# Seven tiles of a layer gathered row by row from SyncE, and comparisons that read PSUM

### What is the reference?

```
def gt_layer(x, src, dst, ntype, etype, Wk, Wq, Wv, Wa, pri, Watt, Wmsg, skip, g, b):
    k, q, v = (typed_linear(x, ntype, W).reshape(n, H, HS) for W in (Wk, Wq, Wv))
    k_j, q_i, v_j = (k[src], q[dst], v[src])
    kw = rel_apply(k_j, etype, Watt)
    a = (kw * q_i).sum(-1) * pri[:, etype].T / SQRT_D
    amax = jax.ops.segment_max(a, dst, num_segments=n)
    ex = jnp.exp(a - amax[dst])
    den = jax.ops.segment_sum(ex, dst, num_segments=n)
    alpha = ex / (den[dst] + 1e-16)
    m = rel_apply(v_j, etype, Wmsg)
    agg = jax.ops.segment_sum(alpha[..., None] * m, dst, num_segments=n)
    out = silu(typed_linear(agg.reshape(n, HID), ntype, Wa))
    ...
```

### Which lines change?

Seven tiles of a layer (`FAR`), each the last of its batch, are no longer gathered by GpSimd. SyncE fetches their rows one by one, 1 KB each, 16 in a batch (32 in two of them), into a buffer `far`, and copies a full buffer into the tile's place. The offsets of queries and rows stand as bytes in two further partitions of the table `window_starts_sb`, 32 words a batch, so that one register load serves both. Their loads and multiplications are added to `edge_tables`. There the row numbers of the comparisons are copied to PSUM and read from it, and the wait of x's gathers for the count is gone.

```
-        row_of = sb("e_row_of", [P, P, G], BF16)
+        row_sb = sb("e_row_of", [P, P, G], BF16)
...
+        row_ps = st.enter_context(nc.psum_tensor("e_row_ps", [P, P * G // 2], F32))
+        row_of = row_ps[:, :].bitcast(BF16).rearrange("p (r g) -> p r g", g=G)
...
+                then(v.tensor_copy(row_sb[:, :, :], c["row"][:, :].rearrange("p (r o) -> p r o", o=1).to_broadcast([P, P, G])))
+                v.tensor_copy(row_ps[:, :], row_sb[:, :, :].rearrange("p r g -> p (r g)").bitcast(F32)).then_inc(s["row_ps"], 1)
...
+                dve.wait_ge(s["bytes_in"], 16 * (2 + len(FAR_RUNS)))
+                for row in SP_ROWS:
+                    offsets = tab["w0"][row:row + 1, :].rearrange("o (b k) -> o b k", k=2 * NB)
+                    v.tensor_scalar(offsets[:, :, 0:NB], offsets[:, :, 0:NB], float(4 * D), None, ALU.mult).then_inc(s["bytes"], 1)
+                    v.tensor_scalar(offsets[:, :, NB:2 * NB], offsets[:, :, NB:2 * NB], float(8 * D), None, ALU.mult).then_inc(s["bytes"], 1)
                 dve.wait_ge(s["pe"], 6)
...
                 for i in range(TT):
-                    if i >= AHEAD:
-                        pool.wait_ge(s["counted"], i - AHEAD + 1)
                     g.indirect_dma_start(out=tab["x"][:, i, :], ...
...
+                def offsets(slot, first_word, words):
+                    row, at = SP_ROWS[slot * 2 // B], slot % (B // 2) * 2 * NB
+                    sp.reg_load(regs[first_word:words], tab["w0"][row:row + 1, at + first_word:at + words])
+
+                def far_rows(record):
+                    for k in range(FAR_ROWS):
+                        j, p = (record * FAR_ROWS + k) // P, (record * FAR_ROWS + k) % P
+                        if p == 0 and j >= 2:
+                            sp.wait_ge(s["far_put"], 16 * (j - 1))
+                        key = sp.snap(regs[NB + k], min_val=0, max_val=8 * D * (N * R - 1))
+                        sp.dma_start(far[j % 2][p:p + 1, :].bitcast(U8), kv_bytes[bass.ds(key, 8 * D)].rearrange("(o w) -> o w", o=1)).then_inc(far_in[j % 2], 16)
+
+                def far_tile(b):
+                    if b in FAR_OF:
+                        j = FAR_OF.index(b)
+                        sp.wait_ge(far_in[j % 2], 16 * P * (j // 2 + 1))
+                        sp.wait_ge(s["sums"], GROUP[b - U] + FAR_TILE // FOUR + 1)
+                        sp.dma_start(rows[b % U][:, FAR_TILE, :], far[j % 2][:, :]).then_inc(s["far_put"], 16)
...
                     if b >= 2:
                         sp.wait_ge(s["spread"], GROUP[b - 1])
+                    if b >= 1:
+                        far_tile(b - 1)
+                    offsets(b, 0, NB + FAR_ROWS if FAR_RECORDS[b] else SIZES[b])
                     for g in range(SIZES[b]):
-                        w = windows(sp, regs, b, g)
-                        sp.dma_start(qw[b % 2][:, g, :], scratch["q"][bass.ds(w, P), :]).then_inc(q_in[b % 2], 16)
+                        w = sp.snap(regs[g], min_val=0, max_val=4 * D * N)
+                        sp.dma_start(qw[b % 2][:, g, :].bitcast(U8), q_bytes[bass.ds(w, 4 * D * P)].rearrange("(p w) -> p w", p=P)).then_inc(q_in[b % 2], 16)
                     if b + 1 < BATCHES:
                         sp.wait_ge(s["hot_t"], b + 1)
                         ranks(b + 1)
+                    for n, record in enumerate(FAR_RECORDS[b]):
+                        if n:
+                            offsets(FAR_SLOT[record], NB, NB + FAR_ROWS)
+                        far_rows(record)
...
+                        if b in FAR_OF and g == FAR_TILE:
+                            continue
                         at = FIRST[b] + g
                         g_.indirect_dma_start(out=rows[b % U][:, g, :], ...
...
+                    if k == FAR_TILE // FOUR and b in FAR_OF:
+                        dve.wait_ge(s["far_put"], 16 * (FAR_OF.index(b) + 1))
```

More of the change, by code:

```diff
@@ L21 @@
 I32 = mybir.dt.int32
+U8 = mybir.dt.uint8
 ALU = mybir.AluOpType
@@ L483, in edge_tables @@
         ROUNDS = B // HOTS
-        AHEAD = 10
         hot_lo = [sb(f"e_hot_lo{u}", [P, P, G], BF16) for u in range(HOTS)]
@@ L496, in edge_tables @@
         ps_h = st.enter_context(nc.psum_tensor("e_ps_h", [P, NT], F32))
-        ps_s = st.enter_context(nc.psum_tensor("e_ps_s", [P, 256], F32))
-        ps_slot = st.enter_context(nc.psum_tensor("e_ps_slot", [P, 512], F32))
+        ps_s = st.enter_context(nc.psum_tensor("e_ps_s", [P, 512], F32))
+        ps_slot = ps_s[:, 256:512]
+        row_ps = st.enter_context(nc.psum_tensor("e_row_ps", [P, P * G // 2], F32))
+        row_of = row_ps[:, :].bitcast(BF16).rearrange("p (r g) -> p r g", g=G)
         LOADS = 2
@@ L518, in _ @@
                 sp.wait_ge(s["stored"], 112)
-                sp.dma_start(tab["w0"][:, :], scratch["w0"].rearrange("(p w) -> p w", p=1)).then_inc(s["rows_in"], 16)
+                sp.dma_start(tab["w0"][0:1, :], scratch["w0"].rearrange("(p w) -> p w", p=1)).then_inc(s["rows_in"], 16)
                 for to, of in ((tab["new"], scratch["new"]), (tab["pass"], scratch["pas"])):
@@ L524, in _ @@
                     sp.dma_start(tab["ranks"][g * H:(g + 1) * H, :, :], rank_d[g].to_broadcast([H, B, P])).then_inc(s["lrb_in"], 16)
+                for row in (0, 1):
+                    half = slice(row * B // 2, (row + 1) * B // 2)
+                    to = tab["w0"][SP_ROWS[row]:SP_ROWS[row] + 1, :].rearrange("o (b k) -> o b k", k=2 * NB)
+                    sp.dma_start(to[:, :, 0:NB], scratch["w0"].rearrange("(o b s) -> o b s", o=1, s=NB)[:, half, :]).then_inc(s["bytes_in"], 16)
+                for record, count, slot in FAR_RUNS:
+                    j, at = record * FAR_ROWS // P, record * FAR_ROWS % P
+                    tile_at = (FIRST[FAR_OF[j]] + FAR_TILE) * P + at
+                    to = tab["w0"][SP_ROWS[slot * 2 // B]:SP_ROWS[slot * 2 // B] + 1, :].rearrange("o (b k) -> o b k", k=2 * NB)
+                    slot %= B // 2
+                    sp.dma_start(to[:, slot:slot + count, NB:2 * NB],
+                                 edge_key[tile_at:tile_at + count * FAR_ROWS].rearrange("(o b k) -> o b k", o=1, k=FAR_ROWS)).then_inc(s["bytes_in"], 16)
                 sp.wait_ge(s["rows_in"], 48)
@@ L565, in _ @@
                 did(v.tensor_scalar(trash[:, :], c["row"][:, 0:TT], float(P), float(NP), ALU.mult, ALU.add))
-                then(v.tensor_copy(row_of[:, :, :], c["row"][:, :].rearrange("p (r o) -> p r o", o=1).to_broadcast([P, P, G])))
+                then(v.tensor_copy(row_sb[:, :, :], c["row"][:, :].rearrange("p (r o) -> p r o", o=1).to_broadcast([P, P, G])))
+                v.tensor_copy(row_ps[:, :], row_sb[:, :, :].rearrange("p r g -> p (r g)").bitcast(F32)).then_inc(s["row_ps"], 1)
                 dve.wait_ge(s["pe"], 2)
@@ L572, in _ @@
                 dve.wait_ge(s["lows"], 1)
+                dve.wait_ge(s["row_ps"], 1)
                 def hots(b, u, i):
@@ L1158 @@
 GROUP = tuple(sum(len(fours) for fours in FOURS[:b]) for b in range(BATCHES + 1))
+SP_ROWS = (32, 64)
+FAR = 7
+FAR_TILE = G - 1
+FAR_ROWS = NB
+FAR_TWICE = (10, 20)
+RECORDS = FAR * P // FAR_ROWS
+FAR_RECORDS = []
+for b in range(BATCHES):
+    done = FAR_RECORDS[-1][-1] + 1 if b > 1 else 0
+    FAR_RECORDS.append(tuple(range(done, min(RECORDS, done + 1 + (b in FAR_TWICE)))) if b > 0 else ())
+FAR_OF = tuple(min(b for b in range(1, BATCHES) if FAR_RECORDS[b] and (FAR_RECORDS[b][-1] + 1) * FAR_ROWS >= (j + 1) * P) for j in range(FAR))
+SPARE = [0, BATCHES - 1]
+FAR_SLOT = {}
+for b in range(BATCHES):
+    for n, record in enumerate(FAR_RECORDS[b]):
+        FAR_SLOT[record] = SPARE.pop(0) if n else b
+assert len(FAR_SLOT) == RECORDS and FAR_OF[-1] < BATCHES - 1
+FAR_RUNS = []
+for record in range(RECORDS):
+    starts = FAR_RUNS and FAR_RUNS[-1]
+    if starts and record * FAR_ROWS % P and FAR_SLOT[record] == starts[2] + starts[1] and FAR_SLOT[record] != B // 2:
+        FAR_RUNS[-1] = (starts[0], starts[1] + 1, starts[2])
+    else:
+        FAR_RUNS.append((record, 1, FAR_SLOT[record]))
 UNTIL = tuple(FIRST[b] + four[-1] + 1 for b in range(BATCHES) for four in FOURS[b])
@@ L1176, in edge_stage @@
         rows = [sb(f"rows{j}", [P, G, 2 * D]) for j in range(U)]
+        far = [sb(f"far{u}", [P, 2 * D]) for u in range(2)]
         qw = [sb(f"qw{u}", [P, G, D]) for u in range(2)]
@@ L1209, in loaded @@
         def loaded(b, late):
-            return 16 * sum(max(n - EARLY, 0) if late else min(n, EARLY) for n in SIZES[b % U:b + 1:U])
+            return 16 * sum(max(SIZES[n] - (n in FAR_OF) - EARLY, 0) if late else min(SIZES[n], EARLY) for n in range(b % U, b + 1, U))
         def windows(engine, regs, b, g):
@@ L1222, in _ @@
                 spent.clear(sp)
-                regs = [sp.alloc_register(f"sp_window{l}_{k}") for k in range(G)]
+                regs = [sp.alloc_register(f"sp_offset{l}_{k}") for k in range(2 * NB)]
+                far_in = [s[f"far_in{u}"] for u in range(2)]
```

(6 more changed lines are left out.)

### What did one profiled run look like?

How to read it: one execution, slowest core, us unless ns; L and a number is a source line. 1 busy time by engine, 2 the same in 40 slices (tenths; PEclk the granted TensorE clock), 3 DMA queues, 4 the chain that set the end, 5 groups by cost and what they waited for, 6 DMA issues and landing times. The chain is left out here.

```text
span 2775.2 us, 49116 instructions
## 1 busy us (share of the span) xinstructions
PE 1630.5 (59%) x11035; PEld 1430.3 (52%) x11035; DVE 2357.1 (85%) x5622; ACT 1295.4 (47%) x4592; POOL 1942.8 (70%) x2030
## 2 busy tenths in 40 slices
PE   2967646555555555555577645656555555565466
PEld 1955445555555555555455445555555555555344
DVE  7977679899888888898587788988999888988588
ACT  1037614444444444444577624444444444444455
POOL 2726677777777777777377677777777777777276
PEclk6579967777777777878698867777778787877655
DMA  5549886666666666665277776666666666665311
GB/s 121 88 169 357 307 233 187 185 186 185 186 185 185 185 185 184 184 183 162 77 287 275 276 217 185 185 185 186 185 186 185 186 185 186 185 185 157 124 47 37
DMA packets 385670, 511.70 MB, mean 184 GB/s; under 512 B 74886, under 2 KB 297788, under 8 KB 372885
## 3 DMA queue, kind: packets, MB, share of 16 engines
q0 software_dynamic: 101952, 328.62, 38.6%
q1 hardware_dynamic: 274328, 178.19, 21.5%
q10 hardware_dynamic: 9104, 1.86, 0.4%
HBM read 381.42 MB, written 142.96 MB: 189 GB/s over the span
## 5 line engine op out<-in xcount | busy, mean ns | idle before, releaser
L1253 POOL DMA_INDIRECT g_rows<-node_kv,edge_key_sb x1564 | 1479.4, 946 | 482.8 <-issue 442.7
L1431 ACT ACTIVATE acc<-g_ps_sum 128x127 f32 x1564 | 413.4, 264 | 848.4 <-DVE g_gained L1365 717.3
L1435 ACT ACTIVATE acc<-acc,g_gained,g_scale x1564 | 600.0, 384 | 2.2 <-issue 1.2
L1492 PE MATMUL g_ps_q<-g_qw,g_hot_t 128*128 128x128 f32 x3128 | 544.9, 327 | 84.1 <-DMA g_qw<-node_q 49.5
L1481 PE MATMUL g_ps_sum<-g_hot,g_rows 128*128 128x128 f32 x3128 | 567.0, 338 | 0.8 <-ACT acc L1435 0.8
L1492 PEld LDWEIGHTS g_ps_q<-g_qw,g_hot_t 128*128 128x128 f32 x3128 | 497.7, 240 | 97.1 <-DMA g_qw<-node_q 50.8
L1481 PEld LDWEIGHTS g_ps_sum<-g_hot,g_rows 128*128 128x128 f32 x3128 | 537.3, 256 | 1.1 <-ACT acc L1435 1.0
L1287 DVE TENSOR_TENSOR g_rows<-g_rows,g_ps_q 128x512 f32<-128x512 f32 (+1 forms) x446 | 256.9, 618 | 95.1 <-DMA g_rows<-node_kv,edge_key_sb 93.8
L1501 PE MATMUL g_ps_a<-ident,g_score 128*112 128x128 f32 x112 | 51.5, 460 | 418.1 <-DVE g_score L1292 418.1
L1501 PEld LDWEIGHTS g_ps_a<-ident,g_score 128*112 128x112 f32 x112 | 18.8, 168 | 443.0 <-DVE g_score L1292 443.0
L1267 DVE TENSOR_TENSOR g_hot_t<-g_rank_row,g_ps_a 128x1792 f32<-128x1792 bf16 x112 | 225.0, 2009 | 23.1 <-DMA g_rank_row<-edge_rank 22.7
(11 more groups left out here) (249 smaller groups left out, 2873.0 us busy)
## 6 DMA issues: line engine op xcount, KB each, us to landing
g_qw<-node_q SPq DMA_DIRECT2D x1564, 64.0 KB
g_rank_row<-edge_rank SPq DMA_DIRECT2D x110, 448.0 KB
g_rows<-node_kv,edge_key_sb POOLq DMA_INDIRECT x1564
node_agg<-n_agg SPq DMA_DIRECT2D x24, 256.0 KB, 2.5
node_rows<-node_x SPq DMA_DIRECT2D x2, 1792.0 KB
node_q<-l_blank_q SPq DMA_DIRECT2D x1, 3200.0 KB
node_q<-n_q_sb,node_slot POOLq DMA_INDIRECT x112
node_kv<-n_kv,node_id POOLq DMA_INDIRECT x112
```

The lines of the kernel that those rows point to most:

```text
L1253: g_.indirect_dma_start(out=rows[b % U][:, g, :], out_offset=None, in_=scratch["kv"][:, :], in_offset=bass.IndirectOffsetOnAxis(ap=tab["ke ...
L1431: a.activation(acc[:, bass.ds(w + 1, P - 1)], ps_sum[q % BANKS][:, n, 1:P], ACT.Copy).then_inc(s["copied"], 1)
L1435: a.activation(at, at, ACT.Identity, scale=scale[b % 2][:, 0, g:g + 1], bias=gained[q % BANKS][:, n:n + 1]).then_inc(s["joined"], 1)
L1492: ins = t.matmul(ps_q[q % BANKS][:, n, :], hot_t[b % 2][:, g, :], qw[b % 2][:, g, :], start=True, stop=True)
```

### How long did it take before?

| what | before |
|---|---|
| median of 3 runs | 2782.27 us (2780.36 to 2783.58) |
| profiled execution | 2776.93 us, span 2775.2 us |
| PE / DVE / ACT / POOL busy | 59% / 85% / 47% / 70% of the span |
| mean granted TensorE clock | 0.759 of full speed |
| stretch 700 to 1190 us (first edge stage) | 28 batches of 14 tiles |
| last gather of x starts | 136.86 us |
| last matmul of the count starts | 150.03 us |
| VectorE's wait for the slot matmuls | 4.30 us, to 165.32 us |

### Did it help?

New time over old: 0.9937, so faster.

The change takes the kernel from 2781.32 us to 2761.95 us (medians of 4 runs each, 2759.83 to 2764.81 after), a ratio of 0.9937 with a 95% interval of 0.9925 to 0.995: 14 to 21 us faster. So the two traces differ by only 12 us, and single spans are not read here for more than that.

What follows compares the result with a forecast made beforehand. GpSimd's gathers were taken to set the pace of the edge stages: 2782.3 us, less 17.5 for 14 gathers, plus 3 for the table stage, gives 2768 us, range 2761 to 2781.

Steps and rivals of the forecast that it cites:

- a gather is worth its full 1.25 us: Edge stages: each gather taken off GpSimd saves 1.25 us; seven a layer save 8.75 us, two layers 17.5 us.
- The condition on that slack: Edge stages: full worth holds while the mean stays under VectorE's 0.93 us wait a batch, some 52 us a layer.
- SyncE's added work fits: Edge stages: 16 row loads of 1 KB take 8.2 to 9.6 us, just fitting SyncE's rest of about 9.5 us.
- offsets kept as bytes make loads cheaper: Edge stages, SyncE: byte offsets should make query and row loads cheaper; nothing counted for queries.
- The table stage's term: Table stage: about 1 us for the PSUM copy and up to 0.06 us a batch, 1 to 4 us together.
- The offset arithmetic: Table stage: the added offset arithmetic falls into VectorE's wait for the slot matmuls; no separate time given.
- The strongest way to the other side: Table stage: PSUM slows comparisons from 1.44 to about 2.7 us, 56 times; kernel some 2840 us; slower overall: 0.16.
- the same rate: Table stage: comparisons with row numbers from PSUM keep their rate, 1.44 us for both.

Runs made afterwards that it cites:

- the edge stages' part alone: The whole change, but table-stage comparisons read SBUF and x's gathers wait for the count as before; 2762.01 us against 2778.25 before, ratio 0.9942.
- the table stage's part alone: The kernel before, with only row numbers read from PSUM and x's gathers without their wait for the count; 2778.81 us against 2778.25, ratio 1.0003.

### Why was the prediction right, point by point?

The forecast was 2768 us, from 2761 to 2781, as a sum of 14 gathers at 1.25 us off the edge stages and 3 us more for the table stage. The mechanism held. That the measured 2761.95 us lies in the range is in part luck: it is 1 us above the lower end, and the second measurement of the same kernel, 2760.73 us, is just below it. Part of that second one's distance is the kernel before, at which the sum starts: 2782.3 us in the sum, 2778.6 us beside the second measurement.

The main cause of the gain: GpSimd's issue of gathers sets the pace of both edge stages, and the change takes 14 of 1564 gathers from it, each worth 1.25 us. With only those gathers left out and nothing loaded in their place (the new table stage and the new offsets kept) the kernel took 2761.82 us against 2778.25 us before; with the change's row loads kept and all gathers back on GpSimd it took 2778.35 us. The change itself took 2761.95 us against 2781.32, and 2760.73 against 2778.6 the second time. With the edge stages' part alone it took 2762.01 us, with the table stage's part alone 2778.81 us, both against 2778.25.

**That a gather is worth its full 1.25 us was right.** 14 of them are 17.5 us; between the first and the last gathers of the two layers a trace of the changed kernel shows 8.0 and 8.6 us less, 16.6 us together. The reading was made from one idle time: in 28 batches VectorE, the next engine in the chain, waited 26.1 us for gathers, 0.93 us a batch, while seven gathers a layer are 8.75 / 56 = 0.16 us a batch.

**The condition on that slack was right too; its size was read somewhat high.** The condition was that a gather is worth its full price only while the total stays under VectorE's wait. With 54 gathers a layer left out the time fell by 93 us to 2685.01, not by 108 x 1.25 = 135 us. VectorE's wait for gathers had vanished from the stretch of 28 batches, and GpSimd waited up to 2.1 us for the sums that free its buffers. Scaled up from that stretch the slack is 0.93 us x 56 x 2 layers = 104 us; the waits of both whole edge stages add up to 43.3 + 50.6 = 93.9 us, near what the gain came to.

**That SyncE's added work fits was right, but by two errors that partly cancel.** The prediction put SyncE's rest at 9.5 us a batch and the 16 row loads at 8.2 to 9.6 us, the pitch of a query load of 128 rows. The rows take less, 6.09 to 6.50 us. But the 9.5 us held a load of offsets into registers, 1.17 us (median), which the prediction left out; with twice the words it takes 2.11 us. So what is left is not 3 us: SyncE's wait for the matmuls that free its query buffers fell from 7.5 us a batch to 0.56 us. Ranks now reach VectorE late at times (4.8 us of waits in 28 batches). It cost no time that shows, since GpSimd's gathers set the pace: 2761.82 us without the row loads, 2761.95 and 2760.73 us with them. The prediction also expected that offsets kept as bytes make loads cheaper, and they are a little: the 14 query loads of a batch take 7.19 us before and 6.88 us after (medians of some 90 batches). That this is worth nothing in time is shown by the kernel with the new offsets and row loads but all gathers on GpSimd: 2778.35 us against 2778.25.

**The table stage's term was on the high side.** I counted 1 to 4 us, and 3 in the sum. The row numbers of the comparisons went to PSUM; the copy there took 1.09 us, and the comparisons did not get slower: 1.43 us a batch instead of 1.44. With this part alone the kernel took 2778.81 us against 2778.25, a ratio of 1.0003 with an interval of 0.9993 to 1.0014. The traces show the cost: the stage's first result of the count comes at 150.92 us instead of 150.29, and VectorE begins the node stage behind it with the multiplication of `pri` at 168.75 us instead of 167.47. Why the delay grows from 0.63 to 1.28 us in between was not looked into. The offset arithmetic did fall into VectorE's wait for the slot matmuls: with the edge stages' part alone that wait ends at 164.80 us, before the 165.32 us of the kernel before. So the sum should have been 2782.3 - 17.5 + 1 = 2766 us. What is left of the first measurement, 19.4 us against 16 to 17, lies within its interval of 14 to 21 us.

**The strongest way to the other side did not come.** It needed the comparisons to fall to one element a cycle with a PSUM source, 2.7 us a batch. The Trainium skill, "VectorE: DVE Perf Modes", section "Why PSUM operands drop a tier", says that a PSUM operand rules out the mode that needs both of SBUF's read ports, and caps an instruction at the mode that packs 16-bit data, two elements a cycle. The trace agrees with that cap: 1792 elements took 1.08 us with one source in PSUM and 1.09 us with both in SBUF. The prediction had counted on the same rate, and gave no reason for it.

### What carries over to other kernels?

Ask of the engine that issues without a pause which engine behind it waits, and for how long in each turn: a unit of work moved away is worth its whole issue time, until the total reaches that wait. Add that wait up over the whole stage; one stretch of it, scaled up, said 104 us where the stage had 93.9. Work that a mostly idle queue can take over is nearly free as long as it fits into the queue's rest in a turn. Read that rest from the list of the queue's waits: a gap in its timeline can hold register loads, as here, where a gap of 2.3 us held 2.1 us of them. Compare a trace's per-instruction time with a second execution before a difference of 3 ns in 946 is given a cause.

### What did the runs show of the hardware?

A load of one row of 1 KB from SyncE holds it for 0.38 us from start to start, against about 0.50 us for a window of 128 rows and 64 KB: rows fetched one by one cost SyncE 0.38 x 128 = 49 us a tile, and GpSimd's one gather of the same 128 rows 1.25 us. It pays here because SyncE had waited 7.5 us a batch. By an estimate from these numbers an eighth tile a layer would not fit into the rest that is left: it wants 49 us, and 0.56 us a batch leaves 31 us in 56 batches. So SyncE, and not VectorE's wait, would be the first to limit this change; no run tried it.

A load of offsets from SBUF into SyncE's registers took 1.17 us (median) with 14 words a batch and 2.11 us with 32.

x's gathers, which run beside the comparisons, took 1131 ns (median) while both sources of a comparison lay in SBUF, and 1000 ns once one lay in PSUM and their wait was gone:

```profile
L679 POOL DMA_INDIRECT node_x<-in_x,node_id x56: 992/1131/1620, 51.9 to 136.9; - x56
```

before, and after:

```profile
L696 POOL DMA_INDIRECT node_x<-in_x,node_id x56: 996/1000/1622, 51.9 to 125.4; - x56
```

Their pitch was 1.43 us before, that of the comparisons, and 1.30 us after; the last one starts 11 us earlier, and the node stage behind does not start earlier for it. The Trainium skill, "SBUF — State Buffer", section "Who interferes with whom", says that a VectorE instruction with two SBUF inputs contends with a GpSimd instruction that reads SBUF. The traces agree, with 131 ns a gather. The placement in PSUM and the wait were changed together, so which of them gave the 131 ns was not tried apart; but the time is one of busy gathers, not of idle time in front of them. In the trace before, the three gathers that start from 62.67 to 65.27 us, ahead of the comparisons, took 0.99 to 1.00 us as well.
